# Which engine copies a head's sums out of PSUM: ScalarE between two exponentials, or VectorE behind the transposed rows

### Which function is being tuned?

```python
hs = jnp.swapaxes(hidden_states, 0, 1)          # 1536 tokens x 192
q = hs @ Wq.T + bq
v = hs @ Wv.T + bv
q = jnp.swapaxes(q.reshape(s, b, NH, HD), 0, 1).reshape(NH, BN, HD)   # 12 heads x 1536 x 16
q = q / jnp.maximum(jnp.linalg.norm(q, axis=2, keepdims=True), 1e-12)
v = jnp.swapaxes(v.reshape(s, b, NH, HD), 0, 1).reshape(BN, NH, HD)
AB = jnp.einsum('hnd,hmd->hnm', q, q)
AA = jnp.sum(q * q, axis=-1, keepdims=True)
sim = -(AA - 2.0 * AB + jnp.swapaxes(AA, -1, -2)) * HD ** (-0.5)
attn = jax.nn.softmax(sim, axis=-1)
out = jnp.einsum('hnm,hmd->hnd', attn, jnp.swapaxes(v, 0, 1))
```

```python
t = rmsnorm(x, norm_scale)
g = jnp.einsum('bth,eh->bte', t, gate_w) + gate_b
top_vals, top_idx = jax.lax.top_k(g, K)
route_w = jax.nn.softmax(top_vals, axis=-1)
```

### What does the change do?

The copy of the sums leaves ACT's sequence and enters VectorE's. It keeps its wait (all 12 blocks of head n-1 added), its source, its target and its signal. On VectorE it stands behind `tT_copy`, and so behind `prep(n + 1)` of the head before, and ahead of `choose`.

```diff
@@ block.scalar, act_head @@
                     nc.scalar.activation(probs[kb % 4], SETS[kb % 2], ACT.Exp, scale=0.5).then_inc(probs_ready, 1)
-                    if kb == 1 and not (isinstance(n, int) and n == 0):
-                        sums_copy(n)
-
-            def sums_copy(n):
-
-                act.wait_ge(probs_used, n * KEYB)
-                nc.scalar.activation(o_acc[:], bank(6)[:, 0:QW], ACT.Identity).then_inc(oacc_ready, 1)
 
             act_head(0)
             with act.Fori(1, NT) as i:
                 act_head(i)
-            sums_copy(NT)
@@ block.vector @@
+            def sums_copy(n):
+
+                dve.wait_ge(probs_used, n * KEYB)
+                nc.vector.tensor_copy(o_acc[:], bank(6)[:, 0:QW]).then_inc(oacc_ready, 1)
+
@@ block.vector, dve_head @@
                 if old:
                     tT_copy(base)
+                sums_copy(n)
+                if old:
                     choose(n - 2, base + 1)
@@ block.vector, the last heads @@
             base = head_base(NT - 1)
             tT_copy(base)
+            sums_copy(NT - 1)
             output(NT - 2, base + 1)
@@
             tT_copy(base + 4)
             choose(NT - 2, base + 5)
             base += 7
+            sums_copy(NT)
             output(NT - 1, base - 1)
```

### What did one profiled run look like?

How to read it: one execution, slowest core, us unless ns; L and a number is a source line. 1 busy time by engine, 2 the same in 40 slices (tenths; PEclk the granted TensorE clock), 3 DMA queues, 4 the chain that set the end, 5 groups by cost and what they waited for, 6 DMA issues and landing times.

```text
span 689.6 us, 17335 instructions
## 1 busy us (share of the span) xinstructions
PE 616.6 (89%) x5055; PEld 422.1 (61%) x5056; DVE 387.9 (56%) x1406; ACT 381.8 (55%) x734; POOL 278.6 (40%) x328
## 2 busy tenths in 40 slices
PE   5988899889886999999999997599999999999970
PEld 5776686568651222222222233389999999999970
DVE  0446867785664146666666535546666666666650
ACT  0223337533434999999999995034444444444430
POOL 3122324232333115555555545404444444444551
PEclk9999999999997999999999999589999999999995
DMA  8999999900027436655555311398989998989945
GB/s 316 421 327 330 331 325 318 326 12 1 12 69 138 119 88 186 172 165 165 163 165 164 72 42 39 121 304 249 246 234 246 239 247 241 245 235 245 240 55 80
DMA packets 78193, 132.63 MB, mean 192 GB/s; under 512 B 36859, under 2 KB 62892, under 8 KB 76876
## 3 DMA queue, kind: packets, MB, share of 16 engines
q1 hardware_dynamic: 64892, 116.79, 55.2%
q0 software_dynamic: 11712, 14.19, 11.2%
q10 hardware_dynamic: 1552, 1.18, 0.5%
HBM read 105.53 MB, written 58.42 MB: 238 GB/s over the span
## 4 chain that ended last, share of the span: by engine, by line
PE 71%; DVE 9%; ACT 7%; issue 4%; POOL 4%; DMA 3%; SPq 1%; POOLq 0%; DVEq 0%; ACTq 0%
PE ps L1032 13%; PE ps L882 13%; PE ps L869 10%; PE ps L1061 9%; PE ps L1042 7%; ACT big L1169 3%; PE ps L713 2%; PE ps L722 2%; ACT big L1125 2%; POOL rstd L516 1%; DVE stat L1262 1%; PE ps L829 1%; DVE mid L1274 1%; PE ps L811 1%; PE ps L1017 1%
## 5 line engine op out<-in xcount | busy, mean ns | idle before, releaser
L1169 ACT ACTIVATE mid<-ps 128x1536 f32<-128x1536 f32 x108 | 153.9, 1472 | 10.5 <-PE ps L869 9.4
L1032 PE MATMUL ps<-mid,big 128*128 128x128 f32 x756 | 99.2, 282 | 0.7 <-ACT mid L1195 0.7
L869 PE MATMUL ps<-mid 52*128 52x512 f16 x432 | 87.7, 393 | 12.0 <-DMA mid<-big 5.6
L659 POOL DMA_INDIRECT out<-mid x32 | 49.7, 1554 | 118.8 <-ACT mid L1214 91.3
L1032 PEld LDWEIGHTS ps<-mid,big 128*128 128x128 f32 x756 | 92.0, 194 | 5.0 <-ACT mid L1195 1.4
L1205 ACT ACTIVATE mid<-mid 128x384 f32<-128x384 f32 x63 | 33.0, 523 | 100.8 <-DVE mid L1624 100.6
L882 PE MATMUL ps<-mid 128*32 128x384 f32 x864 | 85.9, 501 | 0.0
L1624 DVE TENSOR_SCALAR mid<-ps,big 128x128 f32<-128x128 f32 x189 | 54.6, 345 | 48.1 <-issue 35.7
L1061 PE MATMUL ps<-big,mid 128*128 x378 | 67.6, 328 | 0.6 <-DVE mid L1636 0.4
L869 PEld LDWEIGHTS ps<-mid 52*128 52x128 f16 x432 | 16.5, 94 | 74.2 <-ACT mid L1169 36.0
L1061 PEld LDWEIGHTS ps<-big,mid 128*128 128x128 f32 x378 | 60.6, 190 | 1.7 <-issue 1.3
(11 more groups left out here) (231 smaller groups left out, 1057.2 us busy)
## 6 DMA issues: line engine op xcount, KB each, us to landing
big<-w_cat SPq DMA_DIRECT2D x63, 576.0 KB, 4.0
expert_in<-expert_in SPq DMA_DIRECT2D x16, 1774.5 KB, 47.3
big<-expert_in SPq DMA_DIRECT2D x63, 136.5 KB, 3.9
w_cat<-w_a SPq DMA_DIRECT2D x4, 1536.0 KB, 7.7
big<-w SPq DMA_DIRECT2D x2, 2304.0 KB, 9.0
big<-patches SPq DMA_DIRECT2D x8, 512.0 KB, 8.9
big<-patches SPq DMA_DIRECT2D x2, 2048.0 KB, 21.1
w_cat<-w_b SPq DMA_DIRECT2D x2, 1536.0 KB, 7.7
```

What stands on the lines that cost most here:

```text
L659: nc.gpsimd.indirect_dma_start(sums[r], bass.IndirectOffsetOnAxis(ap=tok_idx[q], axis=0), yt[q], None, compute_op=ALU.add).then_inc(y_out[ ...
L869: last = nc.tensor.matmul(SETS[kb % 2][:, c * 512:(c + 1) * 512], keysT[n_par][row:row + STK, kb * P:(kb + 1) * P], qrysT[n_par][row:row + ...
L1032: last = nc.tensor.matmul(banks[half][:, c * P:(c + 1) * P], w1_t[q][:, half * FF + c * P:half * FF + (c + 1) * P], xtT[r][:, 0:P], start= ...
L1169: nc.scalar.activation(probs[kb % 4], SETS[kb % 2], ACT.Exp, scale=0.5).then_inc(probs_ready, 1)
```

### How long did it take before?

| | before |
|---|---|
| median of 3 runs | 691.3 us (691.17 to 693.17) |
| profiled execution, its own time | 691.47 us |
| its span in the trace | 689.6 us |
| granted TensorE clock, mean | 0.96 |
| TensorE busy | 616.6 us (89%) |
| VectorE busy | 387.9 us (56%) |
| ACT busy | 381.8 us (55%) |
| GpSimd busy | 278.6 us (40%) |
| exponentials of 128x1536, 144 in all | 1.47 us each |

### Faster or slower?

Slower: a run takes 2.1% more time than it did.

| | before | changed |
|---|---|---|
| median | 691.34 us (8 runs, 689.89 to 693.17) | 706.11 us (8 runs, 703.29 to 708.76) |
| ratio | | 1.0207, 95% interval 1.0184 to 1.023 |
| profiled execution, its span | 689.6 us | 704.0 us |
| ACT busy | 381.8 us | 379.2 us |
| VectorE busy | 387.9 us | 393.6 us |

The account below looks back on a forecast made before the run. TensorE bounds each 17.0 us head, except 1.46 us of block 11's exponential. Heads 2 to 10 add 10.5 us, head 11 0.6, the last copy 0.4, head 1 nothing: +11.5 us, 702.8 us, range 699 to 706.

Parts of the forecast that it names:

- VectorE's chain: From the transposes of o_acc, 7.7 us behind the weighted block, through GpSimd and prep; shifts with TensorE, so lateness returns every head.
- The strongest counter-argument: VectorE, idle 6.7 us of each 17, slides its chain ahead: 687 to 691 us; faster 0.04, same 0.04.
- head 1: First head of the attention: pays nothing for the moved copy.
- heads 2 to 10, longer period without the clock: TensorE waits 1.15 to 1.2 us for the copy before each first weighted block; cycle about 18.2 us, 9 x 1.17 = 10.5.
- head 11: No prep ahead of its copy, but it waits for the transposed rows: about 0.6 us.
- last copy, behind `choose`: The final copy of the sums stands behind choose on VectorE: about 0.4 us added.
- The time of the copy itself: 384 columns from PSUM on VectorE: about 0.55 us, pipelined to about 0.5, judged by a 128x512 pass at 0.69 us.
- ACT's relief: Removing ACT's 0.37 us copy, eight blocks before block 11's exponential, counts as zero: waits for scores swallow it.

### Why was the prediction right, and what it left out?

**The main cause.** The changed kernel is slower (706.11 against 691.34 us) because VectorE reaches the copy of the sums only behind `prep`, in which it prepares a later head's keys and queries, and the copy of the transposed rows, and TensorE may not start the next head's first weighted block before the copy of the sums. TensorE waited 0.6 us in head 2, 1.1 in head 3, then 1.6 and 1.2 us in turn, and 1.3 in head 10: 11.3 us in heads 2 to 10. With the same copy on the same engine, but put inside `prep`, at the point that VectorE passes as the last block is added, the kernel took 690.65 us, ratio 0.9992 [0.9975, 1.0009] to the kernel before. So neither the engine nor the longer VectorE chain costs anything that shows in the time; the place in VectorE's order does. With the copy one step earlier, ahead of the transposed rows, it took 699.52 us, with waits of 0.8 and 1.2 us instead of 1.2 and 1.6.

**Why the wait comes back every head.** The prediction said that VectorE's chain starts from TensorE's transposes of `o_acc`, later in the same head, so that it shifts with TensorE and a late copy isn't caught up. The traces show this: the copy's end and the block's start lie 0.1 us apart in each head, and the head takes 18.15 or 18.5 us instead of 17.0. The strongest counter-argument was that VectorE idles for 6.7 us of each head and could let its chain slide ahead. But in the kernel before 3.2 us of these lie in waits for TensorE and 2.4 us in waits for GpSimd, inside the chain, and could not be used to come earlier.

**The sum, term by term.** A head is counted from the start of the exponential of the last key block, block 11, of the head before to that of its own; from that of head 1 to block 7's in head 11, 165.2 us became 179.8 us (heads 2 to 10, head 11 and the clock: 14.5 us). Head 1 and the last copy lie outside that stretch.

| term | predicted | measured |
|---|---|---|
| head 1 | 0 | -0.3 us (16.95 to 16.64) |
| heads 2 to 10, longer period without the clock | +10.5 us (9 x 1.17) | +10.7 us |
| head 11 | +0.6 us | +0.6 us (12.15 to 12.77) |
| last copy, behind `choose` (the choice of experts) | +0.4 us | +0.1 us (9.07 to 9.14) |
| half clock behind the waits | not foreseen | +3.2 us |
| sum | +11.5 us | +14.3 us |

The time of the copy itself was right: 0.55 us estimated, 0.54 measured. That the line for heads 2 to 10 came out so close is in part luck, as misses in it nearly cancelled. The waits differ from head to head, which one figure of 1.17 for all missed. Heads 2 and 3 waited less (0.6 and 1.1 us). In every second head from head 4 on VectorE has a pause of 0.3 to 0.4 us at its loop's start, which cost nothing in the kernel before. That makes 1.6 of 1.2. In sum the waits were 11.3 us, 0.8 more than predicted. Against this, ACT's relief was not worth zero, as the prediction had it: the heads grew by only 10.7 us, 0.6 less than the waits. With the copy inside `prep`, where nothing waits for it, a head took 16.88 us instead of 17.00, because one pair of score blocks took 0.98 instead of 1.10 us in the chain. Of ACT's 0.37 us per head, 0.12 reached the period there. Head 1 became 0.3 us shorter.

**The step that was left out is TensorE's clock.** The sum took every instruction at the full clock of the trace before. It had no term for a fall of the clock, and gave no reason for that. In the changed kernel the granted clock went from 2.4 to 1.2 GHz behind a wait of 1.63 us and came back about 6.8 us later; that head lost 3.2 us. Two more traces of the same kernel show the same loss, once in one head and once split over two (1.5 and 1.6 us, with about 3.4 us of half clock each). A measured 3.2 us added to the other terms gives 14.3 of the 14.4 us by which the spans differ. This is why the median of 706.1 us lies at the very edge of the range of 699 to 706 and not at 702.8. The range did not allow for the clock, and that it just reached the result is luck. The Trainium skill ("TensorE: Matmul & The Clock Gate", section "HAM oscillation — how this bites in real kernels") counts such a loss as the throttled time times (1 - 1.2/2.4). By that rule 6.8 us would cost an estimated 3.4 us and 3.4 us an estimated 1.7; the traces come close, with 3.2 and 1.5 to 1.6.

**How far the clock is shown to follow from the waits.** With the copy put off by two scratch copies, the waits grew by 4.7 us in sum, but the stretch by 13.9 us, and half clock came with each of the seven waits of 1.7 us and more; the kernel took 721.97 us. With eight transposes in place of 0.9 us of the wait, the one trace has no half clock and the stretch is 3.0 us shorter, at the same period from head 4 on. The times of that kernel (704.31 us, 701.94 to 707.34) don't separate from those of the changed kernel, so what the clock costs in the mean of many executions is known from three traces, not from a comparison of times. Its six executions fall into three with a mean granted clock of 0.962 or more, at 701.94 to 703.15 us, and three with 0.957 or 0.958, at 705.48 to 707.34 us; the changed kernel's 15 executions have 0.958 at most, at 703.29 us or more. The transposes may thus have kept the clock up in half of the executions. That is not shown, as the mean also moves by what other stages do. Which of the waits is followed by a fall isn't settled: of those of 1.57 to 1.64 us, some were and some were not, and none of 1.3 us or less was. Memory traffic alone does not bring the clock down: the kernel before has full clock at a DMA share of 1.06 in the middle of a head, and so has the changed kernel at 1.07 right behind a wait of 1.58 us. Whether it plays a part beside the wait is open, as no run here took it away.

### What carries over to other kernels?

When a small operation moves to an engine with idle time, ask where that engine is at the moment the result is wanted, and whether its chain is released by the engine that waits. If so, lateness is paid in every turn of the loop, whatever share of time the engine idles. Look for a place inside its sequence that it passes just as the input is complete: here eleven instructions earlier in the order made 706 us into 691 us. And when a change gives TensorE a new repeated pause, count its clock as a term of its own.

### What did the runs show of the hardware?

- In the three traces of the changed kernel half clock came four times, with pauses of TensorE of 1.59 to 1.64 us, in a stage where each head has one such pause of 0.6 to 1.6 us and is busy otherwise. It did not come with five others of 1.57 or 1.58 us. In one trace it was granted within the pause (mean clock 0.82 from 291 to 292 us, the wait ending at 291.95), in another about 0.5 us behind it.
- Half clock lasted about 3.4 us in some heads and about 6.8 us in others, behind waits of the same length (1.64 and 1.63 us), and cost 1.5 and 3.2 us.
- The granted clock stayed full at a DMA share of 1.06 in the kernel before, where TensorE had no such pause.
- The same 128x384 copy out of PSUM took 0.52 us on ACT and 0.54 us on VectorE. But VectorE's next operation started 0.48 us after the start of the copy (338.39 to 338.87, with the copy inside `prep`), and ACT's 0.37 us (339.35 to 339.72, in the kernel before).
